# A depthwise convolution's taps: buffers zeroed once, and eight narrower transfers per channel instead of two

### What is the reference?

```python
def _dw_conv_bn(x, w, gamma, beta):
    C = x.shape[1]
    k = w.shape[-1]
    p = k // 2
    y = jax.lax.conv_general_dilated(x, w, window_strides=(1, 1), padding=((p, p), (p, p)), dimension_numbers=('NCHW', 'OIHW', 'NCHW'), feature_group_count=C)
    mean = jnp.mean(y, axis=(0, 2, 3), keepdims=True)
    var = jnp.var(y, axis=(0, 2, 3), keepdims=True)
    inv = jax.lax.rsqrt(var + EPS)
    return (y - mean) * inv * gamma.reshape(1, -1, 1, 1) + beta.reshape(1, -1, 1, 1)
...
x = x + dw_conv_bn(_ln_c(x), w_large, ...) + dw_conv_bn(_ln_c(x), w_small, ...)
t = t + ffn(_ln_t(t))          # binarized weights, activations quantized by groups
x = x + window_attention(_ln_c(x))
t = t + mixture_of_experts(_ln_t(t))
```

### Which lines change?

The three taps' buffers are set to zero once, by GpSimd, at the start. A channel's transfer then comes, for each half, in four parts of four tile columns (32 partitions) each, which fill only the 34 columns of 40 elements that can hold anything but zeros for these partitions, at a place that differs from part to part; the rest of the buffer stays zero. So a channel has eight transfers of 32 x 1360 elements where it had two of 128 x 1920. SyncE waits for the clearing before the first of them; the counts waited for by ScalarE and VectorE go from 32 to 128 per channel.

```diff
+TAP_COLS = 4
+TAP_LOADS = 2 * TC // TAP_COLS
...
 def load_taps(eng, lines, channel_buffers, c):
     (x_c, taps, small_taps, x_loaded, t_loaded, small_loaded) = channel_buffers
     for half in range(2):
-        eng.dma_start(taps[c % RING][:, half, :], bass.AP(lines.tensor, lines.offset + (half * C + c) * LINE,
-                                                          [[STEP, TC], [1, TR], [1, RUN]])).then_inc(t_loaded[c % RING], 16)
+        for k in range(TC // TAP_COLS):
+            first = TC - (k + 1) * TAP_COLS + 1
+            filled = slice(first * STEP, (first + KL + TAP_COLS - 1) * STEP)
+            at = lines.offset + (half * C + c) * LINE + (k * TAP_COLS + first) * STEP
+            eng.dma_start(taps[c % RING][k * TAP_COLS * TR:(k + 1) * TAP_COLS * TR, half, filled],
+                          bass.AP(lines.tensor, at, [[STEP, TAP_COLS], [1, TR], [1, filled.stop - filled.start]])).then_inc(t_loaded[c % RING], 16)
...
             load_pair(sp, x_pix, channel_buffers, 0)
             sp.wait_ge(lines_stored, 64)
+            sp.wait_ge(taps_cleared, RING)
             load_taps(sp, lines, channel_buffers, 0)
...
         def _(pool):
             ffn.pool(pool)
             attention.pool(pool)
+            for t in taps_of_ring:
+                pool.memset(t[:], 0.0).then_inc(taps_cleared, 1)
             pool.memset(tile_x[:], 0.0).then_inc(tiles_set, 1)
...
             def high_of(c):
-                act.wait_ge(t_loaded[c % RING], 32 * (c // RING + 1))
+                act.wait_ge(t_loaded[c % RING], 16 * TAP_LOADS * (c // RING + 1))
                 before(act, large_made, c - 1)
                 act.activation(spread_to(c, 0), every_shift(c, 0), ACT.Copy).then_inc(hi_spread, 1)
...
             def low_of(c):
-                dve.wait_ge(t_loaded[c % RING], 32 * (c // RING + 1))
+                dve.wait_ge(t_loaded[c % RING], 16 * TAP_LOADS * (c // RING + 1))
                 before(dve, large_made, c - 1)
                 dve.tensor_copy(spread_to(c, 1), every_shift(c, 1)).then_inc(lo_spread, 1)
```

More of the change, by code:

```diff
@@ L174, in norm_statistics @@
         ffn, attention = (prepare(nc, ctx) for prepare in (prepare_ffn, prepare_attention))
+        taps_cleared, taps_of_ring = sem("p1_taps_cleared"), channel_buffers[1]
         block = ctx.enter_context(nc.Block())
```

### What did one profiled run look like?

The page is one execution under the profiler, slowest core; times in us unless marked ns, Lnnn a source line. Parts: engine busy times, 40 slices in busy tenths (PEclk is TensorE's granted clock), DMA queues, the critical chain, the costliest instruction groups (busy, mean ns, idle before and its releaser), DMA issues. The chain is left out here.

```text
span 1742.6 us, 35486 instructions; the slowest of 8 cores (1713.3 to 1742.6 us)
## 1 busy us (share of the span) xinstructions
PE 1535.0 (88%) x12978; PEld 1038.1 (60%) x12978; DVE 1283.9 (74%) x2619; ACT 1046.5 (60%) x1547; POOL 453.0 (26%) x601
## 2 busy tenths in 40 slices
PE   5859989899999999899969899778888895888898
PEld 2327767677777777676745445346666663555555
DVE  6866656578677677566559889888888884678788
ACT  3535545455555555455446489667777774677776
POOL 1000212222222222212258401024444444111210
PEclk9989999999999999999989999879888887699999
DMA  8899999999999999999900000000000000111111
GB/s 259 234 214 214 220 215 229 225 234 239 237 231 238 233 225 224 215 212 221 203 7 1 1 1 1 1 2 2 2 2 2 2 2 2 30 53 44 49 53 57
DMA packets 150350, 210.66 MB, mean 121 GB/s; under 512 B 64420, under 2 KB 113192, under 8 KB 150050
## 3 DMA queue, kind: packets, MB, share of 16 engines
q1 hardware_dynamic: 121196, 113.70, 28.4%
q10 hardware_dynamic: 28982, 94.69, 23.9%
HBM read 178.03 MB, written 3.80 MB: 104 GB/s over the span
## 5 line engine op out<-in xcount | busy, mean ns | idle before, releaser
L514 PE MATMUL p_large<-tile_x,p_matrices 128*128 128x240 f16 (+5 forms) x1440 | 425.2, 295 | 5.0 <-DMA tile_x<-p_pix_x 5.0
L515 PE MATMUL p_large<-tile_x,p_matrices 128*128 128x240 f16 (+5 forms) x1440 | 424.9, 295 | 0.0
L516 PE MATMUL p_large<-tile_x,p_matrices 128*128 128x240 f16 (+5 forms) x1440 | 424.8, 295 | 0.0
L487 POOL TENSOR_TENSOR x<-x,p_small_part 128x336 f32<-128x336 f32 x47 | 43.0, 915 | 580.1 <-ACT p_small_part L642 540.5
L588 ACT ACTIVATE p_matrices<-taps 128x1920 f16<-128x1920 f16 x96 | 172.3, 1795 | 33.6 <-issue 33.6
L514 PEld LDWEIGHTS p_large<-tile_x,p_matrices 128*128 128x128 f16 x1440 | 145.1, 101 | 53.2 <-issue 5.5
L516 PEld LDWEIGHTS p_large<-tile_x,p_matrices 128*128 128x128 f16 x1440 | 141.1, 98 | 48.7 <-issue 0.6
L515 PEld LDWEIGHTS p_large<-tile_x,p_matrices 128*128 128x128 f16 x1440 | 141.0, 98 | 48.0 <-issue 0.2
L686 DVE BATCH_NORM_STATS2 p_part<-p_y 128x6 f32<-128x448 f32 x96 | 60.2, 627 | 133.8 <-PE p_means L566 83.8
L1801 POOL TENSOR_TENSOR a_p_lo<-a_p_f,a_p_hi 128x384 f16<-128x384 f32 x128 | 114.2, 913 | 165.4 <-ACT a_p_f L1643 164.7
L514 PE MATMUL p_small<-p_pix_x,small_taps 128*128 128x336 f16 (+2 forms) x480 | 127.5, 281 | 32.4 <-DMA small_taps<-small_lines 19.8
(11 more groups left out here) (360 smaller groups left out, 4078.2 us busy)
## 6 DMA issues: line engine op xcount, KB each, us to landing
taps<-lines ACTq DMA_DIRECT2D x186, 480.0 KB, 9.4
x_c<-in_x_pix SPq DMA_DIRECT2D x48, 448.0 KB, 10.8
small_taps<-small_lines SPq DMA_DIRECT2D x48, 416.0 KB, 8.6
tile_x<-p_pix_x SPq DMA_DIRECT2D x285, 56.0 KB
p_x_in<-in_x_pix SPq DMA_DIRECT2D x40, 392.0 KB
m_gates<-gates SPq DMA_DIRECT2D x16, 588.0 KB, 4.4
x<-in_x_rev SPq DMA_DIRECT2D x12, 672.0 KB, 11.0
p_y_rows<-p_y SPq DMA_DIRECT2D x285, 21.0 KB
```

What stands on the lines that cost most here:

```text
L514: pe.matmul(out, t_hi, hi, start=first, stop=False)
L515: pe.matmul(out, t_hi, lo, start=False, stop=False)
L516: return pe.matmul(out, t_lo, hi, start=False, stop=last)
```

### How fast was the old version?

| | before |
|---|---|
| time, median of 3 | 1743.33 us |
| the profiled execution, slowest core's span | 1742.6 us |
| PE (TensorE) busy | 1535.0 us, 88% |
| DVE (VectorE) busy | 1283.9 us, 74% |
| ACT (ScalarE) busy | 1046.5 us, 60% |
| POOL (GpSimd) busy | 453.0 us, 26% |
| ACT queue, taps' transfers | x186, 480.0 KB each |
| DMA moved | 210.66 MB, 150350 packets |

### What was predicted before the run?

ScalarE was to replace TensorE as the bound: 6.9 us of added issues less 4.7 us of room per pair, 2.2 x 48 = 108 us, plus a few for SyncE, on 1,743 us; forecast 1,855 us, between 1,795 and 1,895.

### Did it help?

The kernel now needs 13.1% more time.

The changed kernel takes 1974.61 us (median of four executions, 1966.54 to 1981.49), the kernel before 1748.14 us in the same comparison: slower by a factor of 1.131, with a 95% interval of 1.126 to 1.136. The ratio leaves out one execution of the kernel before (1802.92 us), in the slower state that a program on all cores has in some executions.

A forecast was written before the change was run, and what follows sets the result against it.

The forecast's parts named there:

- What bounds before: Large convolution, about 115 to 890 us: TensorE sets the pace, busy 200.00 of 200 us, ScalarE 109.59, DMA share 1.03.
- The transfers have 29% fewer bytes, so those 24.8 us go: TensorE's waits for small taps (19.8 us) and tiles (5.0 us) vanish as taps' transfers shrink from 1,920 to 1,360 columns.
- An issue costs ScalarE's queue the same for a small transfer: ScalarE's queue: each smaller taps' transfer still holds it 0.578 us, so eight cost 4.62 us instead of 1.16.
- Eight issues per channel instead of two: ScalarE's queue: 6.9 us more per pair of channels against 4.7 us of room makes ScalarE the bound, adding 108 us.
- its room behind TensorE: Time ScalarE spends waiting for TensorE, 148.0 + 76.5 us or 4.7 us per pair, taken as free for added issues.
- The prediction's own way to the other side: Small transfers issue much faster than 0.578 us or overlap ScalarE's work; TensorE stays bound, 1,718 us; no separate chance given.
- The clearing of the buffers: GpSimd at the start: zeroing three buffers holds nothing up, since nothing waits for it there.
- A few microseconds for SyncE's eighteen extra issues before the first channel: SyncE's queue before the first channel: its eighteen extra issues add a few microseconds to the total.
- TensorE's own time stays as it is: TensorE's busy time: unstated assumption, as the predicted sum has no term for a change in it.
- The total: Whole kernel: 1,855 us, between 1,795 and 1,895; chance 0.87 of slower by over 2%.

### Why was the prediction right in direction and wrong in size and cause?

**Cause of the measured outcome.** The narrow transfers' source pattern starts with a dimension of 4 (tile columns) where it started with 16, and but for 2.2 of 936.0 us no more than four of their packets in ScalarE's queue are under way at a time. This is read here as 4 of the 16 DMA engines. With the two transfers per channel of the kernel before, cut to 34 columns (the last taps left out), the kernel took 1725.3 us. With nothing changed in that but the source's pattern, first dimension 4 instead of 16 (the taps then come from other places), it took 1995.8 us. With the changed kernel's eight transfers and a first dimension of 32 it took 1765.2 us instead of 1974.6.

The 230.6 us by which the profiled spans differ can be read at TensorE. Its waits for the small taps grew from 19.8 to 128.4 us, and 42.3 us of waits for ScalarE's matrices are new. The largest part of the rest is TensorE's own busy time: the same 12,978 matmuls took 1604.8 us instead of 1535.0, 69.8 us more, at a granted clock of 0.92 in the stretch in which taps are issued, where it was 0.99 before. The trace's clock records hold two values, 1.00 and 0.50. From 115 to 1116 us the changed kernel has 28 stretches at 0.50, 157.0 us together, and each starts 2.2 to 4.7 us after matmuls stopped for a wait of at least 2.5 us. The kernel before has three from 115 to 893 us, 17.1 us together. After a wait of 4.80 us for small taps, up to 594.38 us, the granted clock was 0.53 from 594 to 596 us and 0.62 to 598 us, and then 1.00 again. In the kernel with bytes alone saved and in the one with a first dimension of 32, the granted clock of that stretch was 1.00, and with bytes alone saved TensorE was busy for 1539.4 us. So the waits cost more than their own length.

How full the four are is an estimate from the profile's shares, with the rest of the traffic taken as even over the engines. After the change the queue of the taps takes 9.9% of 16 engines' span, 195 us in the mean over them, hence 781 us on each of four. All traffic in the 955 us in which taps are issued has a share of 0.54, 516 us, so the rest brings 321 us to every engine. That is 1,102 us of packets in 955 us, a share of 1.15. (A share adds up the packets' own times, and it passes 1 in the kernel before too, 1.03.) Two wide transfers with a first dimension of 4 give 1.16 by the same sum. Four transfers per channel of eight tile columns each, first dimension 8, give 1.08 on 8 engines (that kernel took 1804.9 us), and the kernel before has 1.03 on all 16. The mean of 0.54 hides it: twelve engines have 321 us of work in 955 us, a share of 0.34, while four are full. The small taps' transfer is a wide one: sixteen or more of its packets were under way for 20.5 us in the kernel before, and for only 1.4 us in the changed one. That it waits there for the full engines is the author's reading. It landed after 17.2 us here and after 6.5 us with the first dimension of 32. A late landing is not all of it: with half of the taps' issues moved to SyncE the small taps landed after 8.3 us, and TensorE still waited 139.7 us for them: there they are issued late by SyncE, which waits 1.5 us in all for their buffer to come free between 200 and 850 us.

The taps' packets of 4 bytes go with the first dimension of the source's pattern in every run, the queue's other 401 taken as the same: 4 per transfer with 4, 16 with 16 or 32, and 8 with 8 (the queue again has 28,982 packets, 372 x 64 rows and 372 x 8 of 4 bytes among them).

Step by step:

- *What bounds before.* TensorE, busy for 200.00 of 200 us, with 24.8 us of waits for transfers. Right.
- *The transfers have 29% fewer bytes, so those 24.8 us go.* Right for bytes by themselves: with them alone the kernel gained 19 us (1725.3 beside 1744.5). Wrong for the change as made, where TensorE's wait for small taps grew from 19.8 to 128.4 us. This is the step that failed first: it took off bytes from all 16 engines alike and never asked on how many of them the new transfers run.
- *An issue costs ScalarE's queue the same for a small transfer.* The median was 0.578 us and is 0.606 us. Right for the median; some issues are held, for up to 3.4 us.
- *Eight issues per channel instead of two cost ScalarE more than its room behind TensorE, so its program becomes the bound, 2.2 us per pair and 48 x 2.2 = 108 us in all.* This is the term that failed. With half of the taps' issues moved from ScalarE to SyncE the kernel took 1974.8 us, unchanged; that run alone would leave SyncE's queue as a bound. With the transfers spread over 16 engines and all issues left on ScalarE, the whole remaining loss against the saving of bytes alone was 1765.2 - 1725.3 = 40 us (12 us against the kernel before, 1753.0 us in the same comparison), of which TensorE's wait for ScalarE's matrices is 25.4 us. An issue of that run is shorter when nothing holds it (0.308 us at the least instead of 0.605, with one pattern dimension fewer), so 40 us is what is left with these issues, not an exact price of the changed kernel's. The prediction's own way to the other side, issues that overlap ScalarE's work, was seen there: eight issues from 502.22 to 506.78 us left ScalarE idle for 3.53 us.
- *What seems to bear that step out.* ScalarE's long idle time before its own issues after the change (241.1 + 135.2 us) looks like proof of it. It is no bound in the changed kernel: with eight issues per pair taken off ScalarE the time stayed the same.
- *The clearing of the buffers.* Three times 3.3 us on GpSimd, from 5 us on, over long before the first transfer. Right.
- *A few microseconds for SyncE's eighteen extra issues before the first channel.* Not shown. ScalarE's first copy of taps into matrices started 2.9 us later than before (117.3 us instead of 114.4). But it started at 120.8 us with no extra issues (bytes alone saved) and at 111.9 us with all of them (first dimension 32).
- *TensorE's own time stays as it is.* The sum had no term for it; it grew by 69.8 us.
- *The total.* Forecast 1,855 us, at most 1,895; measured 1974.6. The loss came out at about twice the forecast, and mostly from another cause. That the direction was right is luck: nothing in the prediction led to the few DMA engines, and with all the issues that it did reckon with, though somewhat shorter ones, the run with a first dimension of 32 took only 1.014 times the kernel before.

### What carries over to other kernels?

When a transfer is cut into parts, look at the first dimension of its patterns before counting issues. Here first dimensions of 16 and 32 kept up to 16 of the taps' packets under way (1725.3 and 1765.2 us), 8 up to 8 (1804.9 us) and 4 no more than 4 (1974.6 and 1995.8 us), each but for a few microseconds, so cut along the dimension that leaves the first one long. The sign of it here was a mean DMA share that fell (1.03 to 0.54) while an untouched transfer took longer to land (8.6 to 17.2 us). The queue's count of packets, less the rows, then tells how wide a transfer ran: it came to 16, 8 or 4 packets per transfer here, beside 2,198 that are neither. Before blaming an engine's queue for its issues, move some of them to another queue: if the time stays, that engine's issues only fill a wait. The queue that takes them over needs room, though: with the first dimension of 32, moving half of the taps' issues to SyncE made the kernel slower, 1805.0 us instead of 1765.2.

### What did the runs show of the hardware beyond that?

- An issue of ScalarE for 32 x 2,720 bytes took 0.308 us at the least where the source's pattern had two dimensions (first 32), and 0.605 us where it had three (first 4). The medians were 0.596 and 0.606 us.
- TensorE's granted clock fell from 1.00 to 0.50 behind waits for data, in the changed kernel 28 times from 115 to 1116 us. It was 0.53 from 594 to 596 us, after 4.80 us without a matmul, and 1.00 again from 598 us on.
- On ScalarE, issues overlapped running activations: eight issues from 502.22 to 506.78 us cost 3.53 us of idle time.
- A packet's time is no fixed price: the 23,808 taps' packets of 2,720 bytes, and what else their queue holds, took 17.0% of 16 engines' span of 1724.1 us (293 us in the mean over 16) with up to 16 of them under way at once, and 9.9% of 1973.2 us (195 us) with up to four. The median of one of 2,720 bytes was 0.159 and 0.111 us. A low sum of packet time was therefore no sign here of an engine with room.
